# A four-layer attention kernel: the first query tile of the first masked attention moved into the steps of a recurrence

## The edit

Tile 0 of `rows`, for the four lanes of the first quad of A_L1, is made inside the recurrence, with what it needs of the output and query projections, in eight pieces a lane that take the place of fillers in steps 156 to 249: the projection by Cmat of the first 128 positions, the query projection of these, four pieces with 128 key columns for each half of the heads, and two that add the mask. VectorE joins, biases and reduces between them. After the recurrence only tile 1 is left of these. The context pieces begin at step 12 in place of 30; VectorE makes the masked keys and values after the second context in place of after the sixth, and its first two state additions come ahead of the last context and of the fourth lane's piece.

```diff
--- before.py
+++ after.py
@@ -105,6 +105,9 @@
 ALL = LANES
+FIRST_ROWS, ROW_STEPS = 156, 24
+ROW_PIECES = (0, 4, 8, 11, 14, 17, 19, 21)
 CONTEXTS = [(A_L1, 0), (A_A2, 0), (A_CA, 0), (A_A2, 1), (A_L1, 1), (A_CA, 1)]
@@ -119,10 +122,10 @@
     return [to(l) for l in range(LANES)]
-def short_attention(e, a, between=lambda i: None):
+def short_attention(e, a, between=lambda i: None, first=0):
     for l in range(LANES):
-        e.rows(a, l, a.row_groups)
+        e.rows(a, l, a.row_groups[first:])
         if l:
             e.turn(a, l - 1)
     for l in range(LANES):
@@ -260,7 +263,7 @@
 def other_layers(e, quad):
     lockstep(each(e.to_l1))
-    short_attention(e, A_L1, lambda i: e.masks(A_A2, quad, i))
+    short_attention(e, A_L1, lambda i: e.masks(A_A2, quad, i), 1 if quad == 0 else 0)
     lockstep(each(e.to_a1))
     long_levels(e, A_A1)
     lockstep(each(e.to_a2))
@@ -414,7 +417,7 @@
 N_AT = dict(bmat=0, a=NS, cmat=2 * NS, prog=2 * NS + P)
 N_COLS = 2 * NS + 2 * P
-EVENTS = """center var proj
...
+EVENTS = """joined early_queries center var proj
...
 kept keys2 values2 vb_pair vq_clear quantised gated rest rest_k part u result derived vb_clear den_self raw spread_sums self_log self_inverse taken f1_biased""".split()
@@ -562,6 +565,13 @@
         def w(name, cols=D):
             return W[:, W_AT[name]:W_AT[name] + cols]
+        def tile_ahead(a, quad):
+            return a is A_L1 and quad == 0
+        def later(l, quad):
+            return slice(P if quad == 0 else 0, S)
         def vec(name):
             i = VECTORS.index(name)
@@ -791,10 +801,11 @@
                 yield
             def to_l1(l):
-                proj(bank(l, "summed"), NW[0:NS, N_AT["cmat"]:N_AT["cmat"] + P], H[:, :, LANES * quad[0] + l], l)
+                at = later(l, quad[0])
+                proj(bank(l, "summed"), NW[0:NS, N_AT["cmat"]:N_AT["cmat"] + P], H[:, at, LANES * quad[0] + l], l, n=S - at.start)
                 yield
                 pe.wait_ge(*sig["summed"].next("pe", l))
-                proj(side_bank(l, "queries", l), w("l1_q"), x(l), l)
+                proj(side_bank(l, "queries", l), w("l1_q"), x(l)[:, at], l, n=S - at.start)
                 yield
             def to_a1(l):
@@ -939,14 +950,14 @@
             def rows(a, l, groups):
                 for t, g in groups:
-                    first = (t, g) == a.row_groups[0]
+                    first = (t, g) == a.row_groups[1 if tile_ahead(a, quad[0]) else 0]
                     if first and a.alibi:
                         for _ in range(2):
                             last = sig["packed"].next("pe", l)
                         pe.wait_ge(*last)
                     elif first:
                         pe.wait_ge(*sig["qb" if a.quant else "queries"].next("pe", l))
-                    if first and a.cross and l == 0:
+                    if first and a.cross and l == 0 and not tile_ahead(a, quad[0]):
                         pe.wait_ge(*sig["keys2" if a.quant else "km"].next("pe", ALL))
                     if a.quant and not a.cross and t == 0:
                         pe.wait_ge(*sig["km" if l == 0 else "kmb"].next("pe", l))
@@ -1246,7 +1257,35 @@
             mm(BANK[3][:, 0:1], w("l1_q"), der("l1_x"), start=True, stop=True).then_inc(folds_done, 1)
             for _ in range(20):
                 mm(BANK[1][:, :], c["eye"], CB[:, 0:512], start=True, stop=True)
-            first_context, spacing, pieces = 30, 4, 2 + LANES
+            def row_piece(l, i):
+                if i == 0:
+                    if l == 0:
+                        pe.wait_ge(states, 1)
+                        pe.wait_ge(consts_made, 1)
+                        pe.wait_ge(*sig["km"].next("pe", ALL))
+                    claim([6], "joined", l)
+                    proj(BANK[2], NW[0:NS, N_AT["cmat"]:N_AT["cmat"] + P], H[:, 0:P, l], l, n=P)
+                elif i == 1:
+                    claim([6], "early_queries", l)
+                    proj(BANK[2][:, P:2 * P], w("l1_q"), x(l)[:, 0:P], l, n=P)
+                elif i < 6:
+                    if i == 2:
+                        claim([0, 1], "rowmax", l)
+                        pe.wait_ge(*sig["early_queries"].next("pe", l))
+                    for b in range(2):
+                        side, at = slice(64 * b, 64 * b + 64), P * (i - 2)
+                        mm(RING[0][:, 512 * b + at:512 * b + at + P], Q[side, l, 0:P], KM[side, l, at:at + P],
+                           start=(i == 2), stop=False, skip_group_check=True)
+                else:
+                    b = i - 6
+                    last = mm(RING[0][:, 512 * b:512 * b + 512].rearrange("p (h k) -> p h k", k=C), FILL[:, 0:P],
+                              NM_R[:, l * QT:l * QT + 1, :].broadcast_to([P, 8, C]), start=False, stop=True, skip_group_check=True)
+                    if b:
+                        last.then_inc(*sig["rows"].one(l))
+            quad[0] = 0
+            first_context, spacing, pieces = 12, 4, 2 + LANES
             for t in range(1, S):
                 pe.wait_ge(stepped, t)
                 mm(RING[t // 128][0:NS, (t % 128) * B:(t % 128) * B + B], at, H[:, t - 1, :],
@@ -1267,6 +1306,8 @@
                         last = mm(BANK[3][:, (i - 2) * D:(i - 1) * D], CX[:, LANES * q + i - 2, :], w(a.name + "_v"), start=True, stop=True)
                     if i in (1, 1 + LANES):
                         last.then_inc(*sig["proj"].one(ALL))
+                elif 0 <= t - FIRST_ROWS < ROW_STEPS * LANES and (t - FIRST_ROWS) % ROW_STEPS in ROW_PIECES:
+                    row_piece((t - FIRST_ROWS) // ROW_STEPS, ROW_PIECES.index((t - FIRST_ROWS) % ROW_STEPS))
                 else:
                     mm(BANK[1][:, :], c["eye"], CB[:, 0:512], start=True, stop=True)
             pe.wait_ge(states, 3)
@@ -1664,10 +1705,14 @@
                 yield
             def to_l1(l):
-                joined(l, MOD[:, LANES * quad[0] + l:LANES * quad[0] + l + 1], BANK[l])
-                yield
+                at = later(l, quad[0])
+                n = S - at.start
                 dve.wait_ge(*sig["proj"].next("dve", l))
-                plus(Q[:, l, :], aux(l)[:, 0:S], der("l1_q"), "queries", l)
+                v.scalar_tensor_tensor(out=x(l)[:, at], in0=BANK[l][:, 0:n], scalar=MOD[:, LANES * quad[0] + l:LANES * quad[0] + l + 1],
+                                       in1=x(l)[:, at], op0=ALU.add, op1=ALU.add).then_inc(*sig["summed"].one(l))
+                yield
+                dve.wait_ge(*sig["proj"].next("dve", l))
+                plus(Q[:, l, at], aux(l)[:, 0:n], der("l1_q"), "queries", l)
                 yield
             def to_a1(l):
@@ -1959,17 +2004,37 @@
             dve.wait_ge(folds_done, len(FOLDS) + 1)
             v.scalar_tensor_tensor(out=der("l1_q"), in0=BANK[3][:, 0:1], scalar=-1.0, in1=vec("l1_bq"),
                                    op0=ALU.mult, op1=ALU.add).then_inc(x_folded, 1)
-            for a, q in CONTEXTS:
-                keep(a, q)
-            dve.wait_ge(*sig["klb"].last())
-            dve.wait_ge(*sig["kept"].last())
-            for i in range(3):
-                masks(A_L1, 0, i)
-            for done, upto in ((0, 128), (128, 224), (224, S)):
+            def add_states(done, upto):
                 if upto < S:
                     dve.wait_ge(scanned, upto)
                 dve.wait_ge(stepped, upto)
                 v.tensor_tensor(H[:, done:upto, :], H[:, done:upto, :], U[:, 1 + done:1 + upto, :], ALU.add).then_inc(states, 1)
+            quad[0] = 0
+            for n, (a, q) in enumerate(CONTEXTS):
+                if n == 2:
+                    dve.wait_ge(*sig["kept"].last())
+                    for i in range(3):
+                        masks(A_L1, 0, i)
+                if n == len(CONTEXTS) - 1:
+                    add_states(0, 128)
+                keep(a, q)
+            dve.wait_ge(*sig["klb"].last())
+            dve.wait_ge(*sig["kept"].last())
+            dve.wait_ge(x_folded, 3)
+            for l in range(LANES):
+                if l == LANES - 1:
+                    add_states(128, 224)
+                dve.wait_ge(*sig["proj"].next("dve", l))
+                v.scalar_tensor_tensor(out=x(l)[:, 0:P], in0=BANK[2][:, 0:P], scalar=MOD[:, l:l + 1], in1=x(l)[:, 0:P],
+                                       op0=ALU.add, op1=ALU.add).then_inc(*sig["joined"].one(l))
+                dve.wait_ge(*sig["proj"].next("dve", l))
+                plus(Q[:, l, 0:P], BANK[2][:, P:2 * P], der("l1_q"), "early_queries", l)
+                dve.wait_ge(*sig["rows"].next("dve", l))
+                v.tensor_reduce(MX[:, l, 0, :].rearrange("p (b h) -> p b h", b=2), RING[0][:, :].rearrange("p (b h k) -> p b h k", b=2, k=C),
+                                AX.X, ALU.max).then_inc(*sig["rowmax"].one(l))
+            add_states(224, S)
             dve.wait_ge(states, 3)
             v.tensor_copy(MEANS[:, 13:14], der("l1_q")).then_inc(ready, 1)
             for q in range(QUADS):
```

(2 more changed lines are left out.)

## The program it belongs to

```python
def step(s, u_t):
    s = jax.nn.silu(s @ A.T) + u_t
    return (s, s)
_, states = jax.lax.scan(step, jnp.zeros((builder_state.shape[0], S), U.dtype), U.transpose(1, 0, 2))
ssm_out = jnp.einsum('tbs,sh->bth', states, Cmat)
x = residual + ssm_out
mod = program_probs.mean(axis=1) @ W_prog.T + b_prog
return x + mod[:, None, :]
...
q = proj(query, Wq, bq)
k = proj(key, Wk, bk)
v = proj(value, Wv, bv)
scores = jnp.einsum('bhqd,bhkd->bhqk', q, k) / jnp.sqrt(jnp.float32(d))
scores = jnp.where(mask[:, None, :, :] == 0, jnp.float32(-1000000000.0), scores)
p_attn = jax.nn.softmax(scores, axis=-1)
```

## The kernel as it stood

| | us |
|---|---|
| median of 3 executions | 1135.22 |
| lowest and highest | 1125.91, 1136.65 |
| the profiled execution, its own time | 1133.6 |
| span of its profile | 1131.8 |
| TensorE busy in the span | 937.6 (83%) |
| VectorE busy | 568.7 (50%) |
| ScalarE busy | 578.3 (51%) |
| granted TensorE clock, share of full speed, mean | 0.927 |

### Profiler output for the unedited kernel

The page is one execution under the profiler, slowest core; times in us unless marked ns, Lnnn a source line. Parts: engine busy times, 40 slices in busy tenths (PEclk is TensorE's granted clock), DMA queues, the critical chain, the costliest instruction groups (busy, mean ns, idle before and its releaser), DMA issues.

```text
span 1131.8 us, 18916 instructions
## 1 busy us (share of the span) xinstructions
PE 937.6 (83%) x8103; PEld 584.3 (52%) x8119; DVE 568.7 (50%) x965; ACT 578.3 (51%) x1073; POOL 39.7 (4%) x27
## 2 busy tenths in 40 slices
PE   6989999999977776788788899975786689688797
PEld 4555555554553344366564466452344357565456
DVE  5353200205297855543764525568775653755523
ACT  2424233331555776455676353364677564676264
POOL 3000000000100000003000000010000001100000
PEclk9979999998968988799999998986999799999999
DMA  8300000000000000000000000000000000000000
GB/s 220 87 1 1 1 1 1 1 1 1 1 1 1 1 1 1 1 2 1 2 2 1 1 1 19 1 1 1 1 1 1 1 1 1 1 2 2 1 1 19
DMA packets 14002, 10.91 MB, mean 10 GB/s; under 512 B 11296, under 2 KB 12704, under 8 KB 13664
## 3 DMA queue, kind: packets, MB, share of 16 engines
q1 hardware_dynamic: 13920, 9.70, 3.3%
HBM read 8.65 MB, written 1.05 MB: 9 GB/s over the span
## 4 chain that ended last, share of the span: by engine, by line
PE 59%; DVE 22%; ACT 17%; issue 2%; DMA 0%; SPq 0%; DVEq 0%; ACTq 0%
DVE MX L1806 9%; PE BANKS L1067 7%; PE BANKS L1271 6%; PE RING L1252 5%; PE RING L1209 4%; PE RING L1033 4%; DVE R L1850 3%; ACT R L1496 3%; ACT R L1411 3%; PE RING L965 2%; PE BANKS L1223 2%; PE BANKS L729 2%; ACT R L1482 2%; ACT LV L1306 2%; PE RING L736 2%; PE RING L1156 2%
## 5 line engine op out<-in xcount | busy, mean ns | idle before, releaser
L1806 DVE TENSOR_REDUCE MX<-RING 128x4 f32<-128x1024 f32 (+2 forms) x156 | 178.2, 1163 | 37.6 <-PE RING L910 24.4
L1448 ACT ACTIVATE R<-RING 128x1024 f32<-128x1024 f32 (+1 forms) x48 | 42.3, 880 | 143.4 <-PE RING L1038 143.4
L965 PE MATMUL RING<-R,Q 64*128 64x512 bf16 (+2 forms) x322 | 79.0, 548 | 32.1 <-DVE MX L1806 28.2
L1067 PE MATMUL BANKS<-R 128*32 128x256 f32 (+1 forms) x1152 | 84.9, 373 | 16.6 <-ACT R L1496 10.5
L1033 PE MATMUL RING<-Q,R 64*128 64x256 f32 (+1 forms) x556 | 86.7, 367 | 11.2 <-DVE MX L1806 4.3
L1534 ACT ACTIVATE HALVES<-RING 64x8 f32<-64x8 f32 x255 | 43.4, 170 | 101.7 <-PE RING L1252 101.7
L1271 PE MATMUL BANKS<-CB 128*128 128x512 bf16 x204 | 79.5, 390 | 0.0
L1252 PEld LDWEIGHTS RING<-HALVES,NW 64*64 64x64 f32 x510 | 47.9, 131 | 55.9 <-ACT HALVES L1534 51.1
L1252 PE MATMUL RING<-HALVES,NW 64*64 64x8 f32 x510 | 70.9, 209 | 3.9 <-ACT HALVES L1534 3.9
L1482 ACT ACTIVATE R<-RING,QSC 128x1024 f32<-128x1024 f32 x43 | 47.6, 1107 | 46.4 <-PE RING L1038 46.3
L1209 PE MATMUL RING<-HN,W 128*128 128x256 f32 x256 | 60.5, 382 | 7.7 <-DVE HN L1567 5.6
(11 more groups left out here) (265 smaller groups left out, 1790.4 us busy)
## 6 DMA issues: line engine op xcount, KB each, us to landing
W<-in_weights SPq DMA_DIRECT2D x1, 1920.0 KB
XS<-in_xT SPq DMA_DIRECT2D x2, 512.0 KB, 6.5
R<-in_maskT SPq DMA_DIRECT2D x2, 512.0 KB, 8.5
out<-XS SPq DMA_DIRECT2D x8, 128.0 KB, 2.0
CF<-in_cf SPq DMA_DIRECT2D x1, 854.0 KB, 6.8
W<-in_weights SPq DMA_DIRECT2D x1, 768.0 KB
CB<-in_cb SPq DMA_DIRECT2D x1, 712.0 KB, 8.7
R<-in_mask SPq DMA_DIRECT2D x1, 512.0 KB, 5.8
```

The source lines that it names most:

```text
L965: last = mm(dst, q[side, t * P:(t + 1) * P], km[side, g * 512:g * 512 + n], start=True, stop=not a.mask)
L1067: last = mm(dst[32 * j:32 * j + 32, at:at + S], wt, src_of(u, t), start=not written[l, j], stop=left[l, kind, j] == 0, skip_group_check=True)
L1806: v.tensor_reduce(dst, src, AX.X, ALU.max).then_inc(*sig["rowmax"].one(l))
```

## A guess before measuring

TensorE was taken to set the time where work leaves, the chain of matmul, SiLU and matmul where pieces enter. Saving 7.6 us less 2.5 added gave about 5 us faster, 1130 us, between 1122 and 1137.

## Timing with the edit

Slower: a run takes 2.1% more time than it did.

| | before | changed |
|---|---|---|
| median, us | 1135.55 | 1157.92 |
| lowest and highest | 1125.91, 1136.65 | 1152.49, 1159.39 |
| the profiled execution, its span | 1133.6, 1131.8 | 1159.39, 1157.6 |
| granted TensorE clock, mean | 0.927 | 0.895 |
| first to last SiLU of the recurrence | 119.57 to 259.52, 139.95 | 117.35 to 292.66, 175.31 |

The changed kernel is slower by a ratio of 1.0211 (95% interval 1.0171 to 1.0252).

What follows compares the result with a forecast made beforehand.

Steps and rivals of the forecast that it cites:

- Removed after the recurrence: 7.6 us net.: Behind the recurrence: half the projections' columns and four of eight row tiles go, less what is given back; 7.6 us saved.
- the projections: After the recurrence, output and query projections lose half their columns: 7.23 us to about 3.7, so 3.5 us saved.
- the row tiles: After the recurrence, four of eight go, 6.6 us; given back: 1.5 us as VectorE paces lanes, 1 us for TensorE's clock.
- Context pieces and maskings only change places.: In the recurrence, context pieces and VectorE's maskings move to time where VectorE has room; no cost counted.
- Added to the recurrence: 2.0 to 3.0 us.: 32 pieces replace fillers: eight projections at 0.08 us, sixteen score pieces at 0.08 to 0.15, eight mask pieces as wide as fillers.
- TensorE was granted 0.57 of its clock in the 8 us after the recurrence: The row tiles now start inside this low-clock stretch behind the recurrence, which gives back 1 us of the saving.
- The prediction's own way to a slower kernel: In the recurrence, pieces wait on VectorE (stalls of 1 us) or sixteen score pieces cost 0.4 us above fillers: 1138 us.

## Review

### Why the prediction was wrong

The forecast was 1130 us, 5 us faster, with 1122 to 1137 as the range. Measured were 1157.92 us, outside it on the slow side.

**The main cause.** TensorE's granted clock fell from 1.00 (2.4 GHz) to 0.50 (1.2 GHz) at 204.2 us, inside the first piece put into the recurrence, and stayed there for the remaining 88 us, so that a step with a filler took 0.86 us in place of 0.54. The recurrence grew from 140.0 to 175.3 us. That the clock is the main cause, and not the pieces' own time, is shown by a kernel without the tile that had one single projection of the states in place of one filler: it took 1161.72 us in its one execution, with a recurrence of 169.6 us in place of 140.0. The 5.7 us that are left fit, as an estimate, the other pieces at the lower clock (23 steps at 1.04 in place of 0.86 us, 4.1 us) and the fall some 2.3 us earlier (four steps, 1.3 us). Without any such piece, but with all the rest of the change, the time was 1133.48 us, the same as before (ratio 0.9981 to 1.0008).

**"Removed after the recurrence: 7.6 us net."** Right. From the last SiLU to the first column scores it was 21.3 us and is 13.3, so 8.0 us. Of the terms, the projections gave 3.1 (forecast 3.5), the row tiles 4.9 (forecast 6.6 less 1.5 less 1.0, so 4.1).

**"Context pieces and maskings only change places."** Right: alone they made no difference.

**"Added to the recurrence: 2.0 to 3.0 us."** This is the step that failed; 35.4 us were added. It priced a piece by its time beside a filler's, at the clock of before, and took that clock as given. As a price for pieces like the context piece (a 128-column projection that the recurrence already held) it was fair: 24 of them, with 128 rows of weights, in places of the row pieces, added 2.1 us with the clock at 1.00, 0.09 us each against the forecast 0.08. What the score pieces cost in place of a filler at the full clock was not measured. But the step took the projections of the states for the same kind. They read one column in eight, 32 bytes apart ("strided"), and run on 64 rows: 0.70 us against the context piece's 0.49, in a step 0.30 us longer than one with a filler and not 0.08; with the columns side by side 0.48. And it saw the filler as something beside the chain, where it helps to hold the clock: with all pieces side by side the clock fell in 4 of 4 executions, and with the fillers kept beside them in 1 of 10.

**"TensorE was granted 0.57 of its clock in the 8 us after the recurrence"** was in the prediction, put down as 1 us of loss, and was the warning. The projections of the states stand in those 8 us, and moving them into the recurrence moved what they do to the clock along. The trace of before hints at it but does not prove it. There the clock was at 0.50 already when the first of them began: it had fallen at 260.35 us, 0.08 us ahead of it, in a wait of 0.62 us. In the second quad of that kernel the same projections began at full clock, and it fell 1.6 us into them; in the kernel with all of the change but the tile it fell some 3.1 us into those of the first quad. But a wait stands ahead of them each time (1.39 and 0.62 us). The single projection inside the recurrence, with no wait over 0.26 us near it, parts the two. The prediction's own way to a slower kernel named stalls and dearer pieces (1138 us), not the clock.

**Which property of the pieces does it** is settled only in part, by how often the clock fell:

| pieces put into the recurrence | executions with the clock down |
|---|---|
| none (but the context pieces: 128 rows, side by side) | 0 of 10 |
| all, as changed: strided, 64 rows | 4 of 4 |
| all, and every filler kept | 4 of 4 |
| one strided projection, 64 rows | 1 of 1 |
| all, columns side by side | 4 of 4 |
| all, side by side, and every filler kept | 1 of 10 |
| four projections side by side, 64 rows | 3 of 4, the fourth unclear (1139.65 us) |
| one projection side by side, 64 rows | 0 of 1 |
| one strided matmul, 128 rows | 3 of 10 |
| 24 of the context pieces' kind, 128 rows, side by side | 0 of 1 |

Strided columns with all rows, and half the rows without the stride, both bring it down, each alone only in a part of the executions; fillers beside the pieces help once the columns are side by side. Three of the rows rest on one execution. This agrees with a recurrence whose full clock has little to spare, and in which a step that gives the array less work can lose it; no run measured the array's work, and none left a filler out with nothing in its place. What the chip counts, and why the fall comes 0.3 us after the piece's start in some executions and about 3 us after it in others, the runs do not show. In the changed kernel it came after 0.3 us, when about half of the piece had run; so the steps ahead of it may have a share in it. That is argued, not measured.

The Trainium skill, page "TensorE: Matmul & The Clock Gate", section "What's actually happening", says that the lower clock is the default and activity lifts it. By that rule a piece that keeps the array less active can cost the clock, and the trace agrees: 1.00 up to the piece, 0.50 from 0.3 us into it. The same page's section "HAM oscillation — how this bites in real kernels" puts a fall down to long waits between bursts, in which TensorE is idle; the fall measured here differs, since TensorE's matmuls were busy for 84.40 of the 87.00 us before it and no wait near it was over 0.26 us.

**Could it have won?** With the clock kept, by fillers and columns side by side, the change still lost a little, 1.0041 (1.0019 to 1.0062), as pieces and fillers together added 11.1 us to the recurrence and 8.3 were saved behind it. The kernels with the projections' columns side by side read other states than the result needs, so they show times and are no usable kernels; the states would have to lie in another order first. A form without those fillers whose clock holds was not found. As an estimate, 8.0 us saved less the 2 to 3 us that 32 pieces cost at up to 0.09 us each would give about 1130 us.

### What to carry to other kernels

Where a chain of small steps lives by filler matmuls, each filler is part of the time: before replacing one, ask whether the replacement gives the array as much work per time, with all its rows and columns that lie side by side, and look up in the trace what the clock did wherever that very matmul already runs. One short matmul of another kind cost 28 us here, forty times its own length, because the clock did not come back in the steps of the chain, fillers and all, until the denser work behind the recurrence. And a low clock behind a stage is not only a cost to carry along: ask which instruction, and which wait, stood there when it fell.

### What the runs showed of the hardware that was not expected

- A matmul on f32 whose moving columns are 32 bytes apart takes 0.70 to 0.71 us for 128 columns with 64 or 128 rows of weights, 0.48 to 0.49 side by side, both at full clock. With 256 columns, four lanes take 3.94 us starting at full clock and 4.00 at the lower one, so there its rate does not follow the clock.
- Behind one such matmul the clock can halve up to 3 us after it began, with no wait of TensorE over 0.26 us near it.
- At 0.50 the recurrence with its fillers did not regain the clock in 79 us, though steps with a filler, or in every fourth a context piece, had held 1.00 for 83 us before; TensorE's matmuls were busy 76.65 of these 79 us. Fillers back to back did bring it back: ahead of the recurrence in one execution, from 0.50 to 1.00 some 4 us after they began (117.3 to 121.3 us).
- Whether the clock falls can differ between executions of one kernel: 3 of 10 with one strided matmul, two groups of times some 26 us apart.
